# Spreads of the rows of a in front of all features, fewer products of ones, fused waits of the aggregations, new orders and banks

**Profiler page.** How to read it: one execution, slowest core, us unless ns; L and a number is a source line. 1 busy time by engine, 2 the same in 40 slices (tenths; PEclk the granted TensorE clock), 3 DMA queues, 4 the chain that set the end, 5 groups by cost and what they waited for, 6 DMA issues and landing times.

```text
span 174.3 us, 3670 instructions; the slowest of 8 cores (157.1 to 174.3 us)
## 1 busy us (share of the span) xinstructions
PE 167.3 (96%) x1224; PEld 149.8 (86%) x1224; DVE 130.4 (75%) x383; ACT 127.1 (73%) x429; POOL 76.8 (44%) x93
## 2 busy tenths in 40 slices
PE   5999999999999999999999999999999999999980
PEld 2467989999999999999999999899978889887950
DVE  2379766664767868759799798789879979497574
ACT  4264899999996998476556435658888789999810
POOL 0053740998803549058165565310634333034712
PEclk9998888888888888888888888888888888888888
DMA  3899894000000000000000000000000000001102
GB/s 55 230 313 219 300 281 141 6 0 4 0 0 0 4 0 4 0 4 0 0 2 4 0 0 0 0 4 0 6 2 0 0 4 0 0 19 47 63 33 90
DMA packets 4203, 7.99 MB, mean 46 GB/s; under 512 B 468, under 2 KB 2772, under 8 KB 3928
## 3 DMA queue, kind: packets, MB, share of 16 engines
q1 hardware_dynamic: 4128, 7.74, 15.2%
q10 hardware_dynamic: 56, 0.01, 0.0%
HBM read 6.70 MB, written 1.05 MB: 44 GB/s over the span
## 4 chain that ended last, share of the span: by engine, by line
PE 94%; ACT 2%; DVE 1%; issue 0%; POOLq 0%; POOL 0%; DVEq 0%
PE psum L543 10%; PE psum L594 5%; PE psum L713 5%; PE psum L681 5%; PE psum L558 5%; PE psum L559 5%; PE psum L555 5%; PE psum L604 5%; PE psum L509 5%; PE psum L513 4%; PE psum L512 4%; PE psum L483 4%; PE psum L670 4%; PE psum L703 3%; PE psum L640 3%; PE psum L579 3%
## 5 line engine op out<-in xcount | busy, mean ns | idle before, releaser
L1202 POOL TENSOR_TENSOR em_lo<-em_all,em_hi 128x512 fp32r<-128x512 f32 x16 | 21.5, 1354 | 14.4 <-ACT em_hi L789 14.4
L1249 POOL TENSOR_TENSOR rstd<-ve,neg_half 128x1 f32<-128x1 f32 x24 | 14.2, 592 | 27.0 <-DVE ve L1071 24.9
L875 ACT ACTIVATE e_all<-e_all,nb 128x128 f32<-128x128 f32 x64 | 24.9, 403 | 0.0
L555 PE MATMUL psum<-wout_hi,em_lo 128*128 128x256 f32 x64 | 21.3, 333 | 0.0
L543 PE MATMUL psum<-p1t,wh 128*128 128x128 f32 x128 | 19.5, 308 | 0.0
L558 PE MATMUL psum<-wout_lo,em_hi 128*128 128x256 f32 x64 | 19.5, 305 | 0.0
L559 PE MATMUL psum<-wout_hi,em_hi 128*128 128x256 f32 x64 | 19.5, 305 | 0.0
L543 PEld LDWEIGHTS psum<-p1t,wh 128*128 128x128 f32 x128 | 18.6, 223 | 0.2
L509 PE MATMUL psum<-w_hi,xt_lo 128*128 128x344 f32 x44 | 17.0, 387 | 0.0
L1184 POOL TENSOR_TENSOR xt_lo<-xt,xt_hi 128x256 fp32r<-128x256 f32 x6 | 5.7, 948 | 23.8 <-ACT xt_hi L744 23.8
L748 ACT ACTIVATE wh<-psum,one 128x344 f32<-128x344 f32 (+1 forms) x24 | 12.6, 554 | 3.9 <-PE psum L513 3.4
(11 more groups left out here) (150 smaller groups left out, 512.5 us busy)
## 6 DMA issues: line engine op xcount, KB each, us to landing
x_all<-w_out SPq DMA_DIRECT2D x1, 1024.0 KB, 11.8
xn<-x SPq DMA_DIRECT2D x1, 1024.0 KB, 19.5
out<-fin SPq DMA_DIRECT2D x8, 128.0 KB, 1.7
ffn_w<-w_ffn SPq DMA_DIRECT2D x1, 768.0 KB, 14.6
tail<-w_attn SPq DMA_DIRECT2D x3, 256.0 KB, 16.0
e_all<-w_heads SPq DMA_DIRECT2D x2, 344.0 KB, 6.5
xt<-x_t SPq DMA_DIRECT2D x1, 512.0 KB, 8.2
e_all<-w_heads SPq DMA_DIRECT2D x1, 336.0 KB, 7.1
```

Of the source, the lines that this page charges most:

```text
L555: low = mm(dst, lo, wout_hi[:, t, :], start=(t == 0), stop=False)
L875: final = activation(e3[g % R_E3][:, i, :], e3[g % R_E3][:, i, :], ACT.Exp, bias=nb3[g][:, i:i + 1], accum_out=sum3[g][:, head:head + 1])
L1202: P.tensor_tensor(em_lo[g % R_EL][:, part, :], em[g % R_EM][:, part, :], em_hi[g % R_EL][:, part, :].bitcast(fp32), ALU.subtract)._wait_ge ...
L1249: P.tensor_tensor(rstd[i][g][:, :], ve[i][g][:, :], neg_half[:, :], ALU.pow)._wait_ge(*ready).then_inc(s_pool, 1)
```

**Starting point.**

| | before |
|---|---|
| time, median of 3 runs | 176.17 us (175.79 to 176.45) |
| the profiled execution's own time | 175.96 us |
| its span on the slowest core (core 4) | 174.3 us |
| spans of cores 4 and 5, granted TensorE clock | 174.3 and 174.1 us, 0.826 |
| spans of the other six cores, clock | 157.1 to 158.9 us, 0.995 to 1.000 |
| TensorE busy (core 4) | 167.3 us, 96% |
| VectorE, ScalarE, GpSimd busy | 130.4, 127.1, 76.8 us |
| chain that ended last | TensorE 94%, ScalarE 2%, VectorE 1% |

**Task.**

```python
# x: [64, 128, 256], adj: [128, 128], the same for all graphs
def gat(x, adj, W, a):                        # W: [H, F, O], a: [H, 2*O]
    Wh = einsum('bnf,hfo->bhno', x, W)
    f1 = einsum('bhno,ho->bhn', Wh, a[:, :O])
    f2 = einsum('bhno,ho->bhn', Wh, a[:, O:])
    e = f1[:, :, :, None] + f2[:, :, None, :]
    e = where(e > 0, e, 0.01 * e)
    e = where(adj > 0, e, -1e9)
    return einsum('bhnm,bhmo->bhno', softmax(e), Wh)
h = concat_heads(elu(gat(x, adj, W_heads, a_heads)))       # 4 heads
o = elu(gat(h, adj, W_out, a_out))                         # 1 head
y = relu(o @ w1 + b1) @ w2 + b2 + o
x = layernorm(x + layernorm(y) * gamma + beta)
q, k, v = x @ Wq.T + bq, x @ Wk.T + bk, x @ Wv.T + bv      # 8 heads of 32
o = softmax(where(adj == 0, -inf, q @ k.T / sqrt(32))) @ v
out = layernorm(x + o @ Wo.T + bo)
```

**Patch.** The four spreads of `a` stand at places 1, 2, 3 and 6 of TensorE's order, in place of 3, 5, 7 and 9, and the first features at 4 and 5 in place of 1 and 2. The products of ones are 8 in place of 18. On VectorE the zeroing of `a_parts` is a step of its own that needs no load, the split of `a` is three instructions in place of four, and the folds of heads 0 and 1 stand ahead of `w_lo0` and `w_lo1`. `features2` of the first graph follows the first tile of `features1`, where four tiles of `features1` and all four of `features0` stood ahead of it. Each of the 24 `bn_aggr` carries its wait itself, where a wait and a semaphore increment stood ahead of it. The orders of all four engines and all banks are new; the arithmetic is the same.

```diff
--- before.py
+++ after.py
@@ -10,160 +10,161 @@
...
     "tensor": [
         ("warm", (0,)),
-        ("features0", (1, 2, 4, 12, 22, 28, 38, 75)),
-        ("spread_a", (3, 5, 7, 9)),
-        ("features1", (6, 8, 10, 11, 23, 32, 51, 66)),
-        ("features2", (13, 14, 16, 19, 25, 30, 43, 57)),
-        ("scores1", (15, 17, 18, 26, 36, 39, 48, 63)),
+        ("spread_a", (1, 2, 3, 6)),
+        ("features0", (4, 5, 7, 16, 22, 31, 43, 88)),
+        ("features1", (8, 12, 15, 17, 23, 29, 85, 97)),
+        ("features2", (9, 10, 14, 18, 28, 30, 41, 69)),
+        ("scores1", (11, 13, 19, 25, 36, 44, 48, 76)),
...
-        ("colsum", (21,)),
-        ("transpose_p1", (24, 31, 33, 45, 49, 61, 78, 85)),
...
-        ("attend3", (144, 155, 161, 174, 182, 187, 194, 196)),
-        ("out_projection", (148, 158, 175, 178, 186, 192, 197, 198)),
+        ("transpose_p1", (21, 27, 33, 42, 53, 58, 77, 98)),
...
+        ("colsum", (35,)),
...
+        ("attend3", (144, 156, 164, 173, 180, 189, 190, 197)),
+        ("out_projection", (151, 159, 174, 178, 185, 192, 194, 198)),
...
     "vector": [
-        ("x_lo", (0, 2)),
-        ("a_split", (1,)),
-        ("w_lo0", (3,)),
-        ("w_lo1", (4,)),
-        ("fold_heads", (5, 6, 7, 8)),
+        ("x_lo", (0, 10)),
+        ("a_zero", (1,)),
+        ("a_split", (2,)),
+        ("fold_heads", (3, 5, 7, 8)),
+        ("w_lo0", (4,)),
+        ("w_lo1", (6,)),
         ("fold_split", (9,)),
-        ("masks", (10,)),
-        ("masks_late", (11,)),
...
+        ("masks", (11,)),
...
+        ("masks_late", (16,)),
...
-        ("aggr2", (213, 241, 251, 255, 262, 271, 277, 280)),
...
-        ("final_norm", (243, 250, 265, 266, 272, 282, 283, 284)),
...
+        ("aggr2", (233, 242, 249, 254, 263, 272, 278, 282)),
...
+        ("final_norm", (243, 256, 264, 267, 271, 277, 284, 285)),
...
     "scalar": [
-        ("x_hi", (0, 2, 3, 6, 23, 28, 32, 65)),
-        ("w_hi", (1, 4, 5)),
-        ("wh_out0", (7, 10, 11, 16, 37, 55, 56, 96)),
-        ("wh_out1", (8, 9, 12, 13, 40, 66, 75, 100)),
...
-        ("wh_out2", (17, 19, 21, 26, 35, 46, 57, 76)),
-        ("leaky1", (20, 22, 24, 34, 47, 51, 62, 86)),
...
+        ("x_hi", (0, 2, 3, 7, 12, 21, 45, 71)),
+        ("w_hi", (1, 4, 8)),
+        ("wh_out0", (5, 6, 9, 19, 36, 44, 69, 106)),
+        ("wh_out1", (10, 15, 20, 23, 32, 56, 104, 116)),
+        ("wh_out2", (11, 13, 17, 26, 38, 48, 55, 90)),
+        ("leaky1", (14, 16, 27, 30, 51, 58, 70, 93)),
...
     "gpsimd": [
-        ("x_lo_rest", (0, 1, 4, 5, 8, 20)),
+        ("x_lo_rest", (0, 1, 3, 5, 15, 25)),
         ("w_lo2", (2,)),
...
-    "as": (2, 4, 0, 4),
-    "wh0": (0, 1, 3, 3, 3, 0, 6, 3),
-    "wh1": (5, 2, 5, 2, 4, 5, 4, 2),
-    "wh2": (0, 1, 2, 2, 5, 7, 1, 3),
...
-    "y3": (0, 2, 1, 1, 6, 3, 7, 6),
...
+    "as": (2, 1, 4, 7),
+    "wh0": (6, 7, 0, 2, 1, 7, 0, 5),
+    "wh1": (3, 1, 5, 4, 7, 5, 4, 3),
+    "wh2": (2, 6, 3, 6, 6, 3, 3, 7),
...
+    "y3": (6, 7, 5, 7, 3, 0, 4, 2),
...
@@ -205,10 +206,10 @@
     "y3": ("y3_add", 1), "k": ("k_out", 1), "q": ("q_out", 1), "bvo": ("bias_bo", 1), "cs": ("colsum_out", 1),
 }
 
-SIGNALS = {"warm": 0, "scores3": 4, "a_split": 4, "masks_late": 7, "fold_split": 2, "normalise1": 2, "elu2": 2, "mask3a": 2,
+SIGNALS = {"warm": 0, "scores3": 4, "a_split": 3, "masks_late": 7, "fold_split": 2, "normalise1": 2, "elu2": 2, "mask3a": 2,
            "mask3b": 2, "wout_sum": 3}
 
-WARM = 18
+WARM = 8
 FIRST_X = 2
 PLAIN = 2
 
@@ -385,7 +386,7 @@
         s_xt = [sem(f"load_xt{i}") for i in range(4)]
         s_store = [sem(f"out_stored{i}") for i in range(R_FIN)]
-        s_ones, s_passed = sem("constants"), sem("waits_passed")
+        s_ones = sem("constants")
         s_done = {engine: sem(engine + "_steps_done") for engine in PROGRAM}
         s_pe, s_dve, s_act, s_pool = (s_done[engine] for engine in ("tensor", "vector", "scalar", "gpsimd"))
 
@@ -925,13 +926,16 @@
                 V.tensor_tensor(w_lo[:, :, chunk(c)], w_in[:, :, chunk(c)], w_hi[:, :, chunk(c)].bitcast(fp32),
                                 ALU.subtract)._wait_ge(*ready).then_inc(s_dve, 1)
 
+            def a_zero(_):
+                V.tensor_scalar(a_parts[:, :], neg_half[0:LOW + GH, 0:1].to_broadcast([LOW + GH, 2 * F]), 0.0, None,
+                                ALU.mult)._wait_ge(s_ones, 2).then_inc(s_dve, 1)
+
             def a_split(_):
-                V.tensor_copy(sel[:, :], sel_in[:, :])._wait_ge(s_asel, 32).then_inc(s_dve, 1)
-                V.tensor_scalar(a_parts[:, :], neg_half[0:LOW + GH, 0:1].to_broadcast([LOW + GH, 2 * F]), 0.0, None,
-                                ALU.mult)._wait_ge(*done("a_split", 0, 1)).then_inc(s_dve, 1)
-                V.tensor_copy(a_parts[0:GH, :], a_in[:, :])._wait_ge(*done("a_split", 0, 2)).then_inc(s_dve, 1)
+                wait_once(dve, *done("a_zero", 0))
+                V.tensor_copy(a_parts[0:GH, :], a_in[:, :])._wait_ge(s_asel, 32).then_inc(s_dve, 1)
+                V.tensor_copy(sel[:, :], sel_in[:, :]).then_inc(s_dve, 1)
                 V.tensor_tensor(a_parts[LOW:LOW + GH, :], a_in[:, :], a_parts[0:GH, :].bitcast(fp32),
-                                ALU.subtract)._wait_ge(*due(dve, done("a_split", 0, 3))).then_inc(s_dve, 1)
+                                ALU.subtract)._wait_ge(*due(dve, done("a_split", 0, 1))).then_inc(s_dve, 1)
 
             def masks(_):
 
@@ -1062,9 +1066,7 @@
             def bn_aggr(i, g):
-                dve.wait_ge(*due(dve, done(f"stats{i}", g)))
-                dve.sem_inc(s_passed, 1)
-                V.bn_aggr(mv[i][g][:, :], stats[i][g][:, :]).then_inc(s_dve, 1)
+                V.bn_aggr(mv[i][g][:, :], stats[i][g][:, :])._wait_ge(*due(dve, done(f"stats{i}", g))).then_inc(s_dve, 1)
```

More of the change, by code:

```diff
@@ L12 @@
         ("warm", (0,)),
-        ("features0", (1, 2, 4, 12, 22, 28, 38, 75)),
-        ("spread_a", (3, 5, 7, 9)),
[3 rows of a table removed]
-        ("project_bv", (20,)),
-        ("colsum", (21,)),
[3 rows of a table removed]
-        ("features_out_a", (40, 44, 59, 68, 74, 84, 101, 114)),
-        ("features_out_b", (42, 46, 62, 72, 80, 86, 104, 118)),
[3 rows of a table removed]
[L28 to L31, removed]
@@ L32 @@
-        ("values3", (108, 126, 135, 147, 166, 181, 188, 190)),
-        ("keys", (111, 129, 157, 168)),
-        ("queries", (112, 131, 156, 169)),
[5 rows of a table removed]
-        ("out_projection", (148, 158, 175, 178, 186, 192, 197, 198)),
+        ("spread_a", (1, 2, 3, 6)),
[4 rows of a table added]
+        ("project_bv", (20,)),
[3 rows of a table added]
+        ("colsum", (35,)),
+        ("features_out_a", (39, 46, 52, 60, 71, 79, 101, 117)),
+        ("features_out_b", (40, 49, 55, 66, 74, 84, 107, 119)),
[3 rows of a table added]
+        ("transpose_gat", (61, 73, 86, 92, 108, 118, 135, 145)),
@@ L41 @@
+        ("ffn_up", (67, 82, 91, 95, 112, 121, 138, 148)),
+        ("ffn_down", (70, 87, 96, 99, 116, 128, 142, 153)),
+        ("transpose_x1", (103, 105, 123, 124, 147, 149, 162, 163)),
+        ("queries", (110, 132, 154, 167)),
+        ("keys", (111, 130, 155, 168)),
[6 rows of a table added]
+        ("out_projection", (151, 159, 174, 178, 185, 192, 194, 198)),
     ],
     "vector": [
-        ("x_lo", (0, 2)),
-        ("a_split", (1,)),
-        ("w_lo0", (3,)),
-        ("w_lo1", (4,)),
-        ("fold_heads", (5, 6, 7, 8)),
@@ L48 @@
-        ("fold_split", (9,)),
-        ("masks", (10,)),
-        ("masks_late", (11,)),
[3 rows of a table removed]
-        ("bias_bo", (18,)),
[L55 to L58, removed]
[21 rows of a table removed]
-        ("at_norm", (186, 203, 231, 238, 252, 260, 268, 270)),
[4 rows of a table removed]
-        ("final_norm", (243, 250, 265, 266, 272, 282, 283, 284)),
+        ("x_lo", (0, 10)),
@@ new lines @@
+        ("a_zero", (1,)),
[3 more added lines that the diff above has]
+        ("w_lo1", (6,)),
+        ("fold_split", (9,)),
+        ("masks", (11,)),
+        ("mask1", (12, 14, 20, 23, 33, 39, 52, 82)),
+        ("max1", (13, 15, 21, 26, 35, 41, 57, 83)),
+        ("masks_late", (16,)),
+        ("normalise1", (17, 19, 22, 29, 42, 46, 63, 101)),
+        ("bias_bo", (18,)),
+        ("elu1a", (24, 27, 28, 43, 55, 64, 99, 119)),
+        ("elu1b", (25, 31, 34, 50, 58, 68, 102, 128)),
@@ L86 @@
+        ("wo_out", (30, 40, 48, 59, 73, 85, 132, 151)),
+        ("wo_fold", (32, 44, 54, 69, 77, 89, 134, 154)),
[21 rows of a table added]
+        ("at_norm", (188, 212, 227, 239, 248, 261, 265, 275)),
[4 rows of a table added]
+        ("final_norm", (243, 256, 264, 267, 271, 277, 284, 285)),
     ],
     "scalar": [
-        ("x_hi", (0, 2, 3, 6, 23, 28, 32, 65)),
-        ("w_hi", (1, 4, 5)),
-        ("wh_out0", (7, 10, 11, 16, 37, 55, 56, 96)),
-        ("wh_out1", (8, 9, 12, 13, 40, 66, 75, 100)),
-        ("wo_hi", (14, 15, 18, 42)),
[4 rows of a table removed]
-        ("colsum_out", (30,)),
@@ L98 @@
[L98 to L111, removed]
[4 rows of a table removed]
```

(43 more changed lines are left out.)

**Estimate beforehand.** TensorE on cores 4 and 5, at 0.82 of its clock, was taken as the bound. A front 0.9 us later less 0.6 us given back made +0.3 us, 176.5 us; predicted 176.4 us, range 174.0 to 178.4.

**Effect.** Change in run time: -7.9%.

| | before | after |
|---|---|---|
| time, median of 4 executions | 176.31 us (175.79 to 176.55) | 162.42 us (162.31 to 162.60) |
| ratio | | 0.921 (0.919 to 0.923) |
| slowest core of the profiled execution | core 4, 174.3 us | core 4, 161.1 us |
| spans of the eight cores | six at 157.1 to 158.9, two at 174 | all at 159.2 to 161.1 |
| lowest mean granted clock of a core, profiled execution | 0.826 (cores 4 and 5) | 0.979 (core 2) |

A forecast was written before the change was run, and what follows sets the result against it.

The forecast's parts named there:

- the time is that of cores 4 and 5: Whole kernel: cores 4 and 5, TensorE granted 0.82 of its clock from about 12 us on and busy without gap, set the time.
- the sum: Whole kernel: 0.9 us later at the front, less 0.6 us given back, makes +0.3 us.
- The ones end near 5.3, a gain of 1 us or more at the head: TensorE's start: eight ones end near 5.3 us, not 8.17; spreads and first features start near 6 to 7.
- `features2` waits for the folds, 0.9 us net: Graph 0's `features2`: folded columns ready at 15.6 us, work ahead done at 14.7, so TensorE is 0.9 us later.
- the 0.37 of the prediction: VectorE folds: 0.37 us each, 16 before from 11.69 to 17.56 us, 12 counted after the second chunk.
- Given back: 0.5 us from late gaps, 0.1 from the fused wait in the tail: Later stretch and tail: scores some 3 us earlier remove gaps around 24 and perhaps 160 to 170 us (0.5); fused wait 0.1.
- The 4.3 us that it named: Kernel's end: 4.3 us after TensorE's last product, counted with TensorE's start and gaps as all that matters.

**Why the prediction was wrong.**

The prediction was 176.4 us (174.0 to 178.4), no real change; measured were 162.42 us for the changed kernel and 176.31 us for the kernel before.

**The main cause is not in the change.** The measured 14 us are the granted clock of two cores. In the profiled execution of the kernel before TensorE of cores 4 and 5 went to 0.81 of its clock at about 12 us and stayed there (mean 0.826, spans of 174 us where the other six cores took 157 to 159). Its four timed executions, 175.8 to 176.6 us, took as long; in none of the four of the changed kernel did a core fall. Run side by side on two chips afterwards, the kernel before fell so in 19 of 30 executions and the unedited changed kernel in 12 of 20. With no core fallen the changed kernel is slower, ratio 1.011 (1.006 to 1.017) on one chip and 1.011 (1.004 to 1.017) on the other; with a pair fallen it takes 177.9 and 177.8 us (medians) against 176.2 and 176.4. So the change costs 1.4 to 1.8 us either way, and the ratio of 0.921 compares fallen clocks with full ones.

**The step that failed: "the time is that of cores 4 and 5", for both kernels.** The prediction took the clock of 0.82 that the trace showed as given for the changed kernel too. The spans and clocks of the cores already showed that it need not be: six of eight cores with the same program were at 0.995 or more and 16 us faster. The other possible time, some 158 us and the little that an execution's time exceeds its span, could have been read there; the range did not hold it. In an execution with fallen clocks the changed kernel's 177.8 to 177.9 us lie inside the range, but the sum had the change at +0.3 us, and it was +1.4 to +1.7 us there.

**What makes the clock fall was not found.** Fewer ones and the new order do not prevent it: the changed kernel has both, and fell in 12 of 20 executions. That the early burst of ones brings it was tried: with 18 ones put back in the changed kernel, ten executions on one chip kept a clock of 0.989 or more, but that chip let the kernel before fall in only 1 of 19, so this shows only that the burst does not suffice there. Whether four falls of four against none of four in the first measurement were chance, or the change helped there, stays open; on the two chips where falls were common no difference shows (63% and 60%). With these shares and independent executions, four of four and none of four would come together in about 0.4% of cases (0.63 to the fourth times 0.40 to the fourth, an estimate), but executions of one measurement on one chip need not be independent, and the share differs by chip. The Trainium skill, "TensorE: Matmul & The Clock Gate", Part 1, tells of a peak-current limiter that takes a whole die to 13/16 (0.8125) once three of its cores run dense products. The level agrees with the 0.81 in the trace. The reach differs: in 22 of the 31 executions with a fall only one pair fell, such as cores 4 and 5, with the other pair of that die at 0.97 or more, and in 19 of the 50 executions just named no core fell at all. The measurement decides.

**"The ones end near 5.3, a gain of 1 us or more at the head": right on the end, wrong on the gain.** The eight ones ended at 5.45 us (1.88 + 3.57). But TensorE had on most cores not yet risen from 1.2 to 2.4 GHz; with 18 ones it rose during the ones. On core 4 the first eight plain products took 4.95 us where they had taken 2.49, and products stayed 0.29 us apart until 16.7 us. On core 2 of the same execution TensorE was already up at 6.9 us, waited 2.2 us for the bank of the fourth spread of `a`, and fell back to half from 12.5 to about 15.5 us (busy us and instructions of TensorE, its weight loads, VectorE, ScalarE and GpSimd, then the granted clock and the DMA columns):

```profile
8.00:12.00 4.00, 1.80 (x7) 0.81 (x5) 3.18 (x12) 2.52 (x6) 1.33 (x2) 1.00 0.98 301
12.00:16.00 4.00, 4.00 (x15) 3.55 (x15) 3.74 (x21) 1.48 (x3) 2.37 (x2) 0.57 1.02 322
```

In the old order, the cut from 18 to 8 ones alone gave 167 us for 161 in five of ten executions; in the one that was traced, of 163 us, one core fell back to half for some 10 us. In the changed order it costs little: 1.011 of the kernel before at full clock with 8 ones (two chips), 1.011 with 18 (a third chip). On core 4 the time at half rate was spent where TensorE otherwise waits for VectorE: with 8 ones it had no wait for the folds, with 18 it waited 1.5 us.

**"`features2` waits for the folds, 0.9 us net": right in kind, too small.** The score columns, folded from `a` on VectorE, were expected at 15.6 us, 0.9 us after TensorE needed them. With 18 ones in the changed kernel TensorE waits 1.5 to 1.8 us for them (cores 4 and 0) and starts at 16.45 to 16.54, as the fourth spread waits 0.7 to 0.9 us for its bank, which the prediction did not have, and the last folds wait behind it. With 8 ones, on core 4, the products ahead of `features2`, which the prediction set at 14.7 us for the kernel before, were done at 17.2 us, 2.5 us later and not 0.9; there the half rate and the wait for the bank take the place of the wait for the folds, which on five other cores was 0.4 to 0.7 us. (A fold takes 0.34 us; the 0.37 of the prediction spreads a wait of 0.29 us for the last of the spreads over all sixteen.)

**"Given back: 0.5 us from late gaps, 0.1 from the fused wait in the tail": the gaps wrong in sign.** The scores did start earlier, by 1.5 us and not the 3 that were forecast (18.5 us with the change and 18 ones, 20.0 before, core 0), and a gap of 0.5 us at 22 us is gone, but 0.9 us at 27 us came in its place. On a core at full clock TensorE stood still for 2.7 us between 20 us and its last product in the kernel before, and for 4.1 us with the change and 18 ones: 1.4 us lost where 0.5 were to be gained. The time behind the last product fell from 5.0 to 4.7 us, more than the 0.1 of the prediction. (The 4.3 us that it named is the stretch from 170 us on; the last product of core 4 ended at 169.3, so 5.0 us stood behind it.)

**Where the 1.1% are.** With the change and 18 ones the front costs most: TensorE stood still for 2.7 us up to 20 us, where before it had no gap. But no single wait is the price. With two more tiles of `features1` ahead of the first `features2`, which need no folded columns, the wait for the folds went from 1.5 us to none and that of `transpose_p1` for the softmax from 0.9 to 2.0 (core 4); the time did not fall (ratio 1.018, 1.000 to 1.036). The spreads in front under all old later orders, with 18 ones, lost 0.7 us at the front and none behind it, and took 160.4 and 161.5 us at full clock beside 159.7 to 160.8 of the kernel before. So most of the 1.1% appears to come with the new orders, the early `features2` among them, and not with the spreads in front; with two such executions this is an indication and no more. The fused waits were not run alone.

**What to carry to other kernels.**

Before comparing two times of an all-core kernel, lay the spans and granted clocks of all cores side by side; where two cores are 10% longer than six with the same program, the kernel has two times, and a forecast should state both and how often each comes. Judge the change on cores of equal clock: here six cores got slower while the slowest got faster. Cutting products of ones can cost more than the microseconds they hold: ten of them took 2.7 us (6.30 against 3.57), and without them the old order took 6 us more in half of its executions.

**What the runs showed of the hardware.**

- The granted clock falls by pairs of cores (0 and 1, 2 and 3, 4 and 5, 6 and 7), to 0.81, in the one trace of it from 12 us to the end of a span of 174 us. On the two chips where falls were common, of 31 executions with a fall 22 had one pair, 8 two and one three (one of these pairs at 0.93 only). Which pair differs from one execution to the next, and how often it comes differs by chip: 1 of 19, 7 of 13 and 12 of 17 executions of the same kernel.
- A clock of 0.81 cost less than its share. In that trace products of 344 columns start 0.176 us apart on fallen core 4 and 0.158 us on core 0 at full clock (averages of 11 and 13 starts from 16.3 to 18.6 us): 11 to 12% longer, where 1 / 0.81 would give 23%. The spans are 174 us against 157 to 159, some 10%. The first two lines are core 4, the last two core 0:

```profile
16.61 0.35 PE L509 MATMUL psum<-w_hi,xt_lo 128*128 128x344 f32 x1
16.78 0.35 PE L512 MATMUL psum<-w_lo,xt_hi 128*128 128x344 f32 x1
16.58 0.32 PE L513 MATMUL psum<-w_hi,xt_hi 128*128 128x344 f32 x1
16.74 0.32 PE L509 MATMUL psum<-w_hi,xt_lo 128*128 128x344 f32 x1
```

- The column of the granted clock reads 1.00 while TensorE has not yet risen: with the change, 344 columns took 0.29 us (1.2 GHz) on core 4 up to 16.7 us. Only the distance between starts shows it. A fall back from the upper level does show (0.50 to 0.57).
- With eight ones the rise came between about 6 and 16.6 us, on the cores of one execution (up at 6.9 us on core 2, at 16.7 on core 4).
- The length of one wait does not say whether TensorE falls back to half: it did behind waits of 2.2 us (changed kernel, core 2) and 1.68 us (12 ones, core 7), and did not behind 0.92 and 1.78 us (changed kernel with 18 ones, core 0).
